# Conv, window-attention and linear-attention block: ScalarE's function tables loaded by a plan made from its order

### What is the reference?

```python
# layer 0
attn = softmax(q @ k.T / sqrt(d) + bias)             # exp
x = x + proj(attn @ v)
g = a * sigmoid(b)                                   # a, b = split(conv1x1(x)); as tanh
x = x + leaky_relu(conv3x3(g))
# layer 1
x = x + dwconv(x)
y = (x - mu) / sqrt(var + 1e-05)                     # as exp(-0.5 * ln(var + eps))
act_res = silu(conv1x1(y))
t = silu(dwconv(conv1x1(y)))
q, k = elu(t @ wq) + 1, elu(t @ wk) + 1              # exp
z = 1 / (q . mean(k) + 1e-06)                        # as exp(-ln(...))
y = conv1x1((attn * z + lepe(t)) * act_res)
x = x + y;  x = x + dwconv(x)
y = (x - mu) / sqrt(var + 1e-05)                     # as above
x = x + fc2(gelu(fc1(y)))
```

### What does the change do?

```diff
+            def table_plan():
+                sets = {"exp": {0, 6}, "tanh": {0, 18, 10}, "silu": {18}, "gelu": {10}, "ln": {6}}
+                uses = {"ex": "exp", "ke": "exp", "qe": "exp", "sg": "tanh", "ts": "silu", "ar": "silu", "ge": "gelu",
+                        "rs": "ln", "z": "ln"}
+                names = {0: "exp_and_others", 6: "natural_log_exp_and_others", 10: "gelu_and_others",
+                         18: "silu_and_others"}
+                todo = [(job, sets[uses[job[0][:2]]]) for job in jobs(ACT_ORDER) if job[0][:2] in uses]
+                plan, has = {}, {0}
+                for at, (job, need) in enumerate(todo):
+                    if has & need:
+                        has = has & need
+                        continue
+                    left = need
+                    for _, later in todo[at + 1:]:
+                        if not left & later:
+                            break
+                        left = left & later
+                    has = {min(left)}
+                    plan[job] = names[min(left)]
+                return plan
+            TABLE = table_plan()
...
+            act.preload_act_table_set("exp_and_others")
...
                 elif name in ("rs", "rs2"):
                     job = ("va" + name[2:], i, n)
                     wait_filled(act, job)
-                    act.preload_act_table_set("natural_log_exp_and_others")
                     act.activation(pairs(chunk(LV[i % 2], n)), two(job), ACT.Ln, bias=eps_ln).then_inc(free(job), 2)
...
                 elif name == "z":
                     job = ("dn", i, n)
                     wait_filled(act, job)
-                    act.preload_act_table_set("natural_log_exp_and_others")
...
             for name, i, n in jobs(ACT_ORDER):
+                if (name, i, n) in TABLE:
+                    act.preload_act_table_set(TABLE[name, i, n])
                 run(name, i, n)
```

### What did one profiled run look like?

How to read it: one execution, slowest core, us unless ns; L and a number is a source line. 1 busy time by engine, 2 the same in 40 slices (tenths; PEclk the granted TensorE clock), 3 DMA queues, 4 the chain that set the end, 5 groups by cost and what they waited for, 6 DMA issues and landing times. The chain is left out here.

```text
span 850.2 us, 19878 instructions
## 1 busy us (share of the span) xinstructions
PE 761.1 (90%) x8514; PEld 478.3 (56%) x8514; DVE 547.1 (64%) x698; ACT 496.7 (58%) x675; POOL 299.2 (35%) x215
## 2 busy tenths in 40 slices
PE   4799998799889998899899998799799988888997
PEld 3688455586635555576454444486454434775644
DVE  3878125999875125989994136999974018895702
ACT  3475258767252668878553588966442588333146
POOL 2232031274940220246950220498510200785200
PEclk9899999999989996989899999999789998896999
DMA  2200120000002100000011110100001101000101
GB/s 60 46 3 1 30 58 1 2 2 15 2 2 43 55 17 1 16 15 16 1 26 33 43 29 1 30 15 3 15 15 29 30 1 29 15 1 1 30 15 43
DMA packets 34345, 16.77 MB, mean 20 GB/s; under 512 B 27120, under 2 KB 34160, under 8 KB 34258
## 3 DMA queue, kind: packets, MB, share of 16 engines
q1 hardware_dynamic: 32450, 15.28, 7.3%
q10 hardware_dynamic: 1808, 0.22, 0.2%
HBM read 4.87 MB, written 3.54 MB: 10 GB/s over the span
## 5 line engine op out<-in xcount | busy, mean ns | idle before, releaser
L1288 POOL TENSOR_TENSOR SC<-SC,mx 128x768 f32<-128x768 f32 x48 | 77.8, 1621 | 229.4 <-DVE mx L1096 229.3
L568 PE MATMUL ps<-ZP,wdw 48*64 48x384 f32 x1728 | 143.8, 483 | 1.2 <-ACT QH L990 0.8
L1163 DVE SCALAR_TENSOR_TENSOR CT<-TP,vec_sb,CT 112x768 f32<-112x768 f32 x96 | 130.2, 1368 | 1.3
L1149 DVE SCALAR_TENSOR_TENSOR QS<-ZP,vec_sb,QS 112x768 f32<-112x768 f32 x96 | 109.3, 1163 | 0.6
L568 PEld LDWEIGHTS ps<-ZP,wdw 48*64 48x64 f32 x1728 | 66.2, 133 | 72.2 <-issue 65.0
L1135 DVE TENSOR_TENSOR LV<-LV,XB 112x768 f32<-112x768 f32 x24 | 24.7, 1030 | 98.5 <-ACT LV L942 98.5
L659 PEld LDWEIGHTS ps<-vx,PT 128*128 128x128 f32 x576 | 71.6, 204 | 13.3 <-issue 5.9
L659 PE MATMUL ps<-vx,PT 128*128 128x52 f32 x576 | 74.2, 288 | 3.1 <-DVE KX L1170 1.2
L568 PE MATMUL ps<-G,w_sb 48*64 48x384 f32 x864 | 74.2, 494 | 1.9 <-ACT G L907 0.9
L815 PEld LDWEIGHTS ps<-ident_sb 128*128 128x128 f32 x534 | 64.7, 197 | 19.2 <-issue 12.2
L815 PE MATMUL ps<-ident_sb 128*128 128x128 f32 x534 | 71.2, 287 | 2.7 <-DVE XB L1221 1.4
(11 more groups left out here) (173 smaller groups left out, 1383.4 us busy)
## 6 DMA issues: line engine op xcount, KB each, us to landing
XR<-in_x_dram SPq DMA_DIRECT2D x48, 72.0 KB, 2.0
YB<-YF SPq DMA_DIRECT2D x48, 72.0 KB, 2.2
ZP<-XB SPq DMA_DIRECT2D x48, 72.0 KB, 2.3
out_dram<-XB SPq DMA_DIRECT2D x24, 144.0 KB, 2.2
rope_th_sb<-in_rope_th_dram SPq DMA_DIRECT2D x1, 441.0 KB
w_sb<-in_w_dram SPq DMA_DIRECT2D x2, 81.0 KB
wfc_sb<-in_wfc_dram SPq DMA_DIRECT2D x4, 36.0 KB
wln_sb<-in_const_dram SPq DMA_DIRECT2D x6, 9.0 KB
```

Of the source, the lines that this page charges most:

```text
L568: mm = pe.matmul(slot(job)[half(c, HALF), r * BANK:r * BANK + SPX], w[half(r), tap * HALF:(tap + 1) * HALF], shifted(t, d * CROWS + c * WI ...
L1149: dve.scalar_tensor_tensor(out=rows16(T0[n]), in0=win, scalar=wt, in1=rows16(T0[n]), op0=ALU.mult, op1=ALU.add).then_inc(dwc_step, 1)
L1163: dve.scalar_tensor_tensor(out=ct, in0=win, scalar=wt, in1=ct, op0=ALU.mult, op1=ALU.add).then_inc(lepe_step, 1)
L1288: pool.tensor_tensor(sc, sc, bc_last(mx[:, (u % NSC) * 12:(u % NSC) * 12 + 12], TOK), ALU.subtract).then_inc(sub_ready, 1)
```

### How long did it take before?

| | before |
|---|---|
| time, median of 3 runs | 853.96 us (849.56 to 854.5) |
| profiled execution: its time / span | 852.0 us / 850.2 us |
| busy: TensorE / VectorE / ScalarE / GpSimd | 761.1 (90%) / 547.1 (64%) / 496.7 (58%) / 299.2 us (35%) |
| ScalarE's table loads | 91, of 1.283 us each; lines 939 (x24), 990 (x16), 888 (x12), 979 (x12), 959 (x9), 954 (x8), 963 (x5), 902 (x3), 864 and 970 (x1 each) |
| filler matmuls, line 815 | 534, busy 71.2 us |
| TensorE busy, granted clock, in 200 to 300 us | 91.8 us, 0.97 |
| TensorE busy, granted clock, in 300 to 400 us | 91.4 us, 0.88 |
| ScalarE busy in the same two stretches | 47.8 us, 81.2 us |

### What was predicted before the run?

TensorE, busy 761.1 of 850.2 us, was taken to bound the kernel. Gains of 2.6 (tail), 2.6 (logarithm waits), 1.5 (gelu slots) and 1.3 us (other slots) summed to 8.0, with 846.0 us predicted, range 837 to 853.

### Faster or slower?

Run time went down by 2.5%.

The change takes 831.86 us (median of 4 runs, 830.18 to 836.33); the kernel before, run beside it, 854.23 us. The ratio is 0.9752, with a 95% interval from 0.9704 to 0.9799: 22 us faster in the medians, where 8 were forecast. The profiled execution took 830.87 us with a span of 829.1 us, 21.1 us less than the 850.2 us of before.

The account below looks back on a forecast made before the run.

Parts of the forecast that it names:

- The count: On ScalarE: 65 table loads in place of 91; 26 loads of 1.283 us leave, 33.4 us of ScalarE's time.
- the other 89 us: TensorE is busy 761.1 of 850.2 us; only part of the remaining 89 us can come back.
- a way to lose time: Shifted events lower TensorE's clock: 92 us of work at 0.88, not 0.97, costs 9.5 us, 863 us; slower had chance 0.07.
- the tail: Last 50 us: two loads between TensorE's variance and normalised chunk; one dropped, one moved ahead of its wait, 2.6 us.
- the layer norms: Earlier than the tail: TensorE's 5.1 us of direct waits for a logarithm or its normalisation; half taken, 2.6 us.
- the gelu: TensorE waits 4.6 us for slots the gelu frees; ScalarE arrives sooner by skipped loads; a third taken, 1.5 us.
- the slots: Other slots freed sooner where ScalarE is over 70% busy: 1.3 us added.
- Moving loads ahead of their waits: The 10 kept logarithm loads run ahead of their waits, where ScalarE would idle anyway; in the tail one such move counts.

### Why was the prediction wrong: the clock was a term of the gain?

The forecast was 846.0 us, with a range from 837 to 853; the change took 831.86, against 854.23 before (ratio 0.9752, 0.9704 to 0.9799). The main cause of the gain is that 16 table loads of 1.283 us went at the layer norms, where ScalarE had hardly a pause (6.3 us idle ahead of 24 loads): TensorE then waited less and ran less at half clock. By the profiled executions of the whole change, which drops ten more loads, that is 10.9 us of waiting and 10.2 us of busy time for the same matmuls. With those 16 dropped and the ten at the reciprocals kept, the kernel took 837.44 us (ratio 0.9787).

- **The count was right.** 65 loads in place of 91 were forecast and found; ScalarE's busy time fell by 34.0 us.
- **The step that failed: half of the gain was missing from the sum.** The forecast took TensorE's 761.1 us of busy time as given and looked for the gain in the other 89 us only. It named the clock as a way to lose time, with a price of 9.5 us (9.4 by the two granted clocks that it used, 0.97 and 0.88), and added nothing for it to the gain. Yet TensorE's busy time fell from 761.1 to 750.9 us and the work lost to a low clock (span times one less the mean granted clock) from 48.5 to 39.8 us. With four of the loads put back in one stretch where ScalarE was late, the kernel took 841.07 us, 9 us more than the change and more than the loads' own 5.1 us; in its profile TensorE's idle time was the same as with the change, and its busy time 9.8 us higher. In that stretch three pauses of 2.5 us together came back, and the granted clock was 0.50 for 17 us where it was so for 10 with the change; a second stretch, 12 us at 0.57, followed 20 us later.
- **The waits were sized too low.** The sum had 8.0 us for the tail, the layer norms, the gelu and the slots; TensorE's idle time fell by 10.9. TensorE's direct waits for a logarithm or for its normalisation were 7.0 us and not the 5.1 that were counted (two rows, of 1.0 and 0.9 us, were left out), and they fell to 1.1, where a gain of 2.6, half of the 5.1, was taken; those for the gelu's slots fell from 4.6 to 2.6, a gain of 2.0 where 1.5 was taken. The 1.3 us for other slots stood on no row. Direct waits make up 7.9 of the 10.9 us; the rest lies in rows that name neither. How far one late load reaches shows at one place: three loads that started within 7 us delayed the third logarithm by 4.2 us.
- **The tail was sized too high**, 2.6 us forecast. From the first layer norm of the last part to the end of the chain it is 37.87 us before and 36.50 after, 1.4 us. The second load does stand ahead of its wait, but behind another job's wait in ScalarE's list, and the next matmul result was there before the load ended.
- **Moving loads ahead of their waits was worth little;** the forecast gave it a share in the tail only. With all 36 kept and moved, 852.81 us (ratio 0.9972); with the change's 10 moved back, 830.9 us (0.9709).
- **A load has no fixed price.** Dropping only the 10 at the reciprocals gave nothing (ratio 1.0001): TensorE's idle time fell by 2.9 us and its busy time rose by 3.4. The 24 needless ones put where ScalarE waits for convolutions cost nothing (829.85 us, 0.9731), and 36 more at the logarithms cost 46.2 us; by the profile 30.3 of 49.1 us are TensorE's busy time there.
- **The clock is a lever by itself.** With 20 filler matmuls in one pause of 5.3 us in the change, a following stretch of 17 us went from a granted clock of 0.50 to 1.00; the kernel's 827.57 us are by the intervals not told apart from the change. Six pauses filled gave 824.39 us, clear of them, and 847.66 us in the kernel before, which keeps all its loads. Three moved jobs with five filled pauses gave 816.99 us.

The Trainium skill, "TensorE: Matmul & The Clock Gate", section "HAM oscillation — how this bites in real kernels", says of a kernel whose bursts of matmuls wait for transfers that each wait sends the array back to half rate. The traces here agree for a wait for VectorE: 0.50 behind the pause of 5.29 us, 1.00 with the pause filled.

Two things stay open. The split into 10.9 us of waiting and 10.2 us of clock comes from one profiled execution of each kernel, and the length of the half-clock stretches varies from run to run (mean clock 0.943 to 0.954 over four runs of the change). The spans and clocks of all runs bear it out: the work lost to the clock is 42.2 us on average over those four, and 52.0 over 39 runs of the kernel before beside the other kernels. And in the stretch where ScalarE was late, the pauses could not be filled to see the clock apart from the loads: by the order of the jobs all four slots wait for ScalarE there, so a filler has no place to write; no run shows it.

### What carries over to other kernels?

Price an instruction on a side engine by whether that engine has a pause before its next due result, not by its length and not by direct waits alone (7.9 of 21 us here). Where it makes TensorE pause, even by a microsecond here and there, look at the granted clock of the stretch behind the pause: half of this change's gain lay there, in matmul time, and the waits did not show it. Place a load as late as the job that needs it allows, or in a known pause: set at once behind the last user, the loads held up copies that TensorE waited for (6.3 us of such waits became 16.2), and the kernel took 843.46 us.

### What did the runs show of the hardware?

A load of the set that is already loaded is not free: it takes the same 1283 ns, as the three in a row at 317 to 325 us and the 24 needless ones (30.8 us) show.

The Trainium skill, "ScalarE: Activation LUTs", section "What ACT_TABLE_LOAD costs", gives about 1283 ns for the load, with which the trace agrees, and about 1380 ns of drain for every switch to another set. The second is not to be seen here: at a switch from the logarithm's set to the gelu's, in the kernel before, the load starts 0.02 us behind the end of the job ahead of it (at 329.16 us), and the gelu starts 1.29 us after the load's start:

```profile
329.18 1.28 ACT L990 ACT_TABLE_LOAD   x1
330.47 0.90 ACT L990 ACTIVATE QH<-ps,fc1b 128x768 f32<-128x768 f32 x1
```
